# Graph-attention layer on one core: the set-up stage rebuilt and its orders changed

## What was changed

W's scale no longer comes from the largest absolute element (VectorE) but from sums of absolute values that ScalarE accumulates, and a gets a scale in the same way. W·a moves from PE (transposes of W, 32 fp32 matmuls) to 16 multiply-and-sum instructions on VectorE against a broadcast copy of a. The high halves of W move from GpSimd to VectorE. The transposes of h are split into halves straight from PSUM, with two PSUM places instead of one, and `rows_product` uses these halves, 6 fp16 matmuls for each batch instead of 2 in fp32. W is loaded before the later batches of x. The lists of PE, ScalarE and VectorE are reordered. Eight leading spaces are left out of each line.

```diff
-hT = e[:, 2:4, :]
-wT = rows16[:, 0].rearrange("p x n -> p (x n)").bitcast(F32).rearrange("p (q k) -> p q k", k=F)
-hT16_soon = rows16[:, 2].rearrange("p x n -> p (x n)").rearrange("p (b x k j) -> p b x k j", b=2, x=2, k=KC)
-hT16_late = wt[:, 3].rearrange("p x c i -> p (x c i)").rearrange("p (b x k j) -> p b x k j", b=2, x=2, k=KC)
+prod = e[:, 2:4, :].rearrange("p h n -> p (h n)").rearrange("p (c d) -> p c d", d=D)
+a_sb = rows16[:, 0].rearrange("p x n -> p (x n)").bitcast(F32).rearrange("p (h s d) -> p h s d", h=HEADS, s=2)
+hT16_places = [rows16[:, h].rearrange("p x n -> p (x n)").rearrange("p (b x k j) -> p b x k j", b=2, x=2, k=KC)
+               for h in (1, 2)]
...
-hT_ps = f_ps[:, 0:KC, :]
+hT_ps = [f_ps[:, KC * u:KC * (u + 1), :] for u in range(2)]
+rows_ps = [f_ps[0:2 * HEADS, k, :] for k in range(BATCHES)]
...
+size_ps = f_ps[:, 3, 0:2 * P].rearrange("p (u i) -> p u i", u=2)
+idle_ps = tp[:, 1, BANK:BANK + 2 * P]
...
-    sp.dma_start(a_rows[:, :], a.rearrange("h (q d) o -> (h q) (d o)", d=P)).then_inc(a_in, 16)
+    for f in range(KC):
+        sp.dma_start(w_sb[:, f, :], W_k[:, f, :]).then_inc(w_in[f], 16)
     for k in range(1, BATCHES):
-        if k == BATCHES - 1:
-            for f in range(KC):
-                sp.dma_start(w_sb[:, f, :], W_k[:, f, :]).then_inc(w_in[f], 16)
         sp.dma_start(x_sb[:, LB * k:LB * (k + 1), :], x_t[:, LB * k:LB * (k + 1), :]).then_inc(
             x_batch_in[k], 16)
+    sp.dma_start(a_sb.rearrange("p h s d -> p (h s d)"), a.rearrange("h d o -> o (h d)").to_broadcast(
+        [P, HEADS * 2 * D])).then_inc(a_in, 16)
...
-    pool.wait_ge(scale_step, 4)
-    nc.gpsimd.tensor_scalar(w16[:, 0], w_sb, w_scale[:, 0:1], None, ALU.mult).then_inc(w_hi_ready, 1)
...
+    def spread_sizes():
+        pe.wait_ge(size_ready, KC + 1)
+        for f in range(KC):
+            pe.matmul(size_ps[:, 0, :], size[:, f:f + 1].to_broadcast([P, P]), ident[:, :],
+                      start=(f == 0), stop=(f == KC - 1))
+        pe.matmul(size_ps[:, 1, :], size[:, KC:KC + 1].to_broadcast([P, P]), ident[:, :],
+                  start=True, stop=True).then_inc(size_spread, 1)
     def transpose_h(k):
         pe.wait_ge(h_ready, k + 1)
-        wait(pe, hT_ready, k)
+        if k == 1:
+            pe.wait_ge(scale_step, 1)
+        wait(pe, hT_split, k - 1)
         for f in range(KC):
             for b in range(LB):
-                last = pe.transpose(hT_ps[:, f, b * P:(b + 1) * P], h_sb[:, LB * k + b, f * P:(f + 1) * P],
-                                    ident[:, :])
+                last = pe.transpose(hT_ps[k % 2][:, f, b * P:(b + 1) * P],
+                                    h_sb[:, LB * k + b, f * P:(f + 1) * P], ident[:, :])
         last.then_inc(hT_in_psum, 1)
     def rows_product(k):
-        pe.wait_ge(hT_ready, k + 1)
-        pe.wait_ge(wa_ready, 1)
-        wait(pe, rows_ready, k - 1)
-        for f in range(KC):
-            last = pe.matmul(rows_ps[k % 2], wa[:, f, :], hT[:, f, COLS * k:COLS * (k + 1)],
-                             start=(f == 0), stop=(f == KC - 1))
+        pe.wait_ge(hT_split, BATCHES - 1 if k < 2 else BATCHES)
+        pe.wait_ge(wa_split, 1)
+        passes = [(f, y, z) for y, z in ((0, 0), (1, 0), (0, 1)) for f in range(KC)]
+        for n, (f, y, z) in enumerate(passes):
+            last = pe.matmul(rows_ps[k], wa16[:, z, f, :], hT16(k, y)[:, f, :],
+                             start=(n == 0), stop=(n == len(passes) - 1))
         last.then_inc(rows_in_psum, 1)
...
-    def h_times_w(t):
+    def h_times_w(t, parts):
...
     pe.wait_ge(ident_ready, 1)
-    stay_busy(44)
-    transpose_w(0)
-    transpose_w(1)
-    transpose_a()
+    stay_busy(50)
+    spread_sizes()
     transpose_h(0)
-    pe.wait_ge(w_max_ready, 1)
-    pe.matmul(w_max_ps, w_max[:, :].to_broadcast([P, P]), ident[:, :], start=True,
-              stop=True).then_inc(w_max_spread, 1)
-    pe.wait_ge(scale_step, 1)
-    stay_busy(10)
-    w_times_a()
-    transpose_h(1)
-    h_times_w(0)
+    stay_busy(16)
+    for part in whole:
+        h_times_w(0, (part,))
+        h_times_w(1, (part,))
+        if part == (1, 0):
+            transpose_h(1)
+    for t in range(2, 5):
+        h_times_w(t, whole)
     transpose_h(2)
-    rows_product(0)
-    rows_product(1)
+    h_times_w(5, whole)
+    h_times_w(6, whole)
     transpose_h(3)
-    h_times_w(1)
-    rows_product(2)
-    rows_product(3)
-    h_times_w(2)
+    for k in range(BATCHES):
+        rows_product(k)
+    h_times_w(7, whole)
+    h_times_w(8, whole)
     transpose_src()
-    for t in range(3, TILES):
-        h_times_w(t)
-    for t in range(TILES):
+    for t in range(9, TILES):
+        h_times_w(t, whole)
+    weighted_sum(0, 0)
+    weighted_sum(0, 1)
+    transpose_head(0)
+    weighted_sum(0, 2)
+    weighted_sum(0, 3)
+    for t in range(1, TILES):
...
-    def copy_hT(k):
...
+    def add_up_w(f):
+        act.wait_ge(w_in[f], 16)
+        nc.scalar.activation(prod[:, LB * f:LB * (f + 1), :].rearrange("p c d -> p (c d)"), w_sb[:, f, :], ACT.Abs,
+                             accum_out=size[:, f:f + 1]).then_inc(size_ready, 1)
+    def add_up_a():
+        act.wait_ge(a_part_in, 16)
+        nc.scalar.activation(a_size[:, :], a_part[:, :], ACT.Abs,
+                             accum_out=size[:, KC:KC + 1]).then_inc(size_ready, 1)
+    def hi_hT(k):
         act.wait_ge(hT_in_psum, k + 1)
-        nc.scalar.copy(hT[:, :, COLS * k:COLS * (k + 1)],
-                       hT_ps).then_inc(hT_ready, 1)
+        nc.scalar.copy(hT16(k, 0), hT_ps[k % 2]).then_inc(hT_hi_ready, 1)
     def copy_rows(k):
         act.wait_ge(rows_in_psum, k + 1)
-        nc.scalar.mul(rows[:, COLS * k:COLS * (k + 1)], rows_ps[k % 2], 1.0 / H_SCALE).then_inc(rows_ready, 1)
-    def copy_wT(half):
...
-    def copy_aT():
...
-    def copy_wa():
...
+        act.wait_ge(scale_step, 5)
+        nc.scalar.mul(rows[:, COLS * k:COLS * (k + 1)], rows_ps[k], rows_unit[0:2 * HEADS, 0:1]).then_inc(rows_ready, 1)
...
+        if t == 0 and h == 2:
+            act.wait_ge(group_in_tp, TILES)
         nc.scalar.activation(rows16[:, h, 0], e[:, h, :], ACT.Copy, scale=W_SCALE).then_inc(hi_of_rows[h], 1)
+    act.dma_start(a_part[:, :], a.rearrange("h d o -> (h d o)").rearrange("(p q) -> p q", p=P)).then_inc(
+        a_part_in, 16)
+    add_up_a()
     root(0)
+    add_up_w(0)
+    add_up_w(1)
+    normalise(0)
     root(1)
-    normalise(0)
+    hi_hT(0)
+    normalise(1)
+    hi_ht(0)
     root(2)
-    copy_wT(0)
-    normalise(1)
+    hi_hT(1)
     root(3)
-    copy_wT(1)
-    copy_aT()
-    copy_hT(0)
-    copy_wa()
+    hi_ht(1)
+    hi_ht(2)
     normalise(2)
-    copy_hT(1)
+    hi_ht(3)
+    hi_ht(4)
     normalise(3)
-    hi_ht(0)
-    copy_hT(2)
+    hi_ht(5)
+    hi_hT(2)
+    hi_hT(3)
     copy_rows(0)
     copy_rows(1)
-    copy_hT(3)
-    hi_ht(1)
+    hi_ht(6)
     copy_rows(2)
     copy_rows(3)
+    hi_ht(7)
     act.wait_ge(std_ready, BATCHES)
     nc.scalar.activation(warm[:, :], std[:, 0:1], ACT.Exp)
-    hi_ht(2)
-    hi_ht(3)
+    hi_ht(8)
     leaky(0, 0)
-    hi_ht(4)
+    hi_ht(9)
     leaky(0, 1)
-    hi_ht(5)
     exp(0, 0)
-    hi_ht(6)
+    hi_ht(10)
+    hi_rows(0, 0)
+    hi_ht(11)
     leaky(0, 2)
-    hi_ht(7)
-    hi_rows(0, 0)
-    hi_ht(8)
+    hi_ht(12)
     exp(0, 1)
-    hi_ht(9)
+    hi_ht(13)
+    hi_rows(0, 1)
+    exp(0, 2)
+    hi_ht(14)
     leaky(0, 3)
-    hi_ht(10)
-    hi_rows(0, 1)
-    hi_ht(11)
-    exp(0, 2)
-    hi_ht(12)
-    hi_ht(13)
     hi_rows(0, 2)
-    hi_ht(14)
     hi_ht(15)
     leaky(1, 0)
     exp(0, 3)
     for t in range(1, TILES):
         leaky(t, 1)
         exp(t, 0)
+        if t == 1:
+            leaky(t, 2)
         hi_head(t - 1)
-        leaky(t, 2)
+        if t > 1:
+            leaky(t, 2)
         exp(t, 1)
         hi_rows(t, 1)
         leaky(t, 3)
...
-    def hi_hT(k):
-        dve.wait_ge(hT_ready, k + 1 if k < 2 else BATCHES)
-        nc.vector.tensor_copy(hT16(k, 0), hT[:, :, COLS * k:COLS * (k + 1)]).then_inc(hT_hi_ready, 1)
     def lo_hT(k):
         dve.wait_ge(hT_hi_ready, k + 1)
-        nc.vector.tensor_tensor(hT16(k, 1), hT[:, :, COLS * k:COLS * (k + 1)], hT16(k, 0),
-                                ALU.subtract).then_inc(hT_split, 1)
-    def find_w_max():
...
+        nc.vector.tensor_tensor(hT16(k, 1), hT_ps[k % 2], hT16(k, 0), ALU.subtract).then_inc(hT_split, 1)
+    def hi_w():
+        dve.wait_ge(scale_step, 4)
+        nc.vector.tensor_scalar(w16[:, 0], w_sb, w_scale, None, ALU.mult).then_inc(w_hi_ready, 1)
     def lo_w():
         dve.wait_ge(w_hi_ready, 1)
-        nc.vector.scalar_tensor_tensor(w16[:, 1], w_sb, w_scale[:, 0:1], w16[:, 0],
-                                       ALU.mult, ALU.subtract).then_inc(w_split, 1)
+        nc.vector.scalar_tensor_tensor(w16[:, 1], w_sb, w_scale, w16[:, 0], ALU.mult,
+                                       ALU.subtract).then_inc(w_split, 1)
+    def w_times_a(k):
+        dve.wait_ge(a_in, 16)
```

(200 more changed lines are left out.)

## What the kernel has to compute

```python
# x (2048, 256), adj (2048, 2048), W (256, 4*256), a (4, 512, 1), all float32
h = jnp.maximum(_layernorm(x, axis=-1), 0.0)
ht = (h @ W).reshape(N, 4, 256).transpose(1, 0, 2)
src = jnp.einsum('hnd,hd->hn', ht, a[:, :256, 0])
dst = jnp.einsum('hnd,hd->hn', ht, a[:, 256:, 0])
e = jax.nn.leaky_relu(src[:, :, None] + dst[:, None, :], 0.01) + adj[None]
att = jax.nn.softmax(e, axis=-1)
h_prime = jnp.einsum('hij,hjd->hid', att, ht)
return x + h_prime.mean(axis=0)
```

## Baseline

| | |
|---|---|
| median of 3 runs | 458.36 us (457.49 to 460.07) |
| profiled execution, its own time | 459.91 us |
| its span | 458.1 us |
| PE busy | 440.0 us (96%) |
| VectorE (DVE) busy | 382.5 us (83%) |
| ScalarE (ACT) busy | 377.2 us (82%) |
| GpSimd (POOL) busy | 6.1 us (1%) |
| DMA queue 1, share of 16 engines | 81.5% |

### Profiler output for the unedited kernel

The page is one execution under the profiler, slowest core; times in us unless marked ns, Lnnn a source line. Parts: engine busy times, 40 slices in busy tenths (PEclk is TensorE's granted clock), DMA queues, the critical chain, the costliest instruction groups (busy, mean ns, idle before and its releaser), DMA issues.

```text
span 458.1 us, 8623 instructions
## 1 busy us (share of the span) xinstructions
PE 440.0 (96%) x3689; PEld 370.2 (81%) x3689; DVE 382.5 (83%) x404; ACT 377.2 (82%) x308; POOL 6.1 (1%) x7
## 2 busy tenths in 40 slices
PE   6589989999999999999999999999999999999997
PEld 4474433398989898989898989898989898989896
DVE  4843588769999999989898989898989898989720
ACT  1345599689999999898989898989898989898610
POOL 0400000000000000000000000000000000000000
PEclk9858999999999999999999999999999999999999
DMA  8200344499999999989999999998999999998910
GB/s 279 112 1 1 162 207 92 93 214 206 224 183 231 179 238 192 225 167 224 173 229 175 226 161 225 157 240 177 229 152 216 170 245 174 218 164 137 162 47 12
DMA packets 209686, 79.25 MB, mean 173 GB/s; under 512 B 200656, under 2 KB 206816, under 8 KB 207088
## 3 DMA queue, kind: packets, MB, share of 16 engines
q1 hardware_dynamic: 209648, 78.70, 81.5%
HBM read 26.22 MB, written 2.13 MB: 62 GB/s over the span
## 4 chain that ended last, share of the span: by engine, by line
PE 90%; DVE 4%; ACT 2%; DMA 2%; issue 1%; SPq 1%
PE f_ps L341 73%; PE tp L320 6%; PE tp L309 6%; DMA e<-in_L_gnn_W_dram 2%; PE f_ps L285 2%; PE f_ps L267 2%; DVE e L609 2%; ACT e L437 1%; PE f_ps L276 1%; DVE ht L585 1%; DVE var_eps L547 1%; PE tp L253 1%; DVE rows L628 0%; DVE stats L542 0%; ACT ht L423 0%
## 5 line engine op out<-in xcount | busy, mean ns | idle before, releaser
L341 PE MATMUL f_ps<-ht,wt 128*128 128x256 f16 x3072 | 338.1, 273 | 0.0
L341 PEld LDWEIGHTS f_ps<-ht,wt 128*128 128x128 f16 x3072 | 300.6, 98 | 34.8
L609 DVE CUSTOM_DVE_ANT_0 e<-e,adj_sb 128x2048 f32<-128x2048 f32 x64 | 146.2, 2284 | 7.3 <-DMA adj_sb<-in_adj_dram 3.6
L445 ACT ACTIVATE e<-e,neg_max 128x2048 f32<-128x2048 f32 x64 | 127.4, 1991 | 1.4 <-DVE neg_max L609 1.4
L437 ACT ACTIVATE e<-dst_rows,src_col 128x2048 f32<-128x2048 f32 x64 | 127.5, 1991 | 0.4 <-DMA dst_rows<-dst_dram 0.4
L628 DVE SCALAR_TENSOR_TENSOR rows<-e,rows 128x2048 f16<-128x2048 f32 x48 | 110.0, 2291 | 17.5 <-ACT rows L459 16.9
L459 ACT ACTIVATE rows<-e 128x2048 f16<-128x2048 f32 x33 | 63.0, 1910 | 0.9
L453 ACT ACTIVATE wt<-tp 128x1024 f16<-128x1024 f32 x32 | 30.9, 1017 | 22.7 <-PE tp L320 22.7
L616 DVE SCALAR_TENSOR_TENSOR wt<-tp,wt 128x1024 f16<-128x1024 f32 x32 | 37.6, 1217 | 6.1 <-ACT wt L453 6.1
L648 DVE SCALAR_TENSOR_TENSOR x_out<-f_ps,row_inv,x_out 128x256 f32<-128x256 f32 x64 | 30.6, 478 | 11.9 <-PE f_ps L341 11.8
L320 PE MATMUL tp<-ident,e 128*128 128x128 f32 x256 | 30.6, 273 | 0.0
(11 more groups left out here) (54 smaller groups left out, 120.5 us busy)
## 6 DMA issues: line engine op xcount, KB each, us to landing
adj_sb<-in_adj_dram SPq DMA_DIRECT2D x16, 1024.0 KB, 5.9
dst_rows<-dst_dram SPq DMA_DIRECT2D x4, 1024.0 KB, 9.3
x_out<-in_x_dram SPq DMA_DIRECT2D x16, 128.0 KB, 2.8
out_dram<-x_out SPq DMA_DIRECT2D x16, 128.0 KB, 2.5
wt<-in_x_dram SPq DMA_DIRECT2D x3, 512.0 KB, 6.5
wt<-rows SPq DMA_TRANSPOSE x96, 4.6
e<-in_L_gnn_W_dram SPq DMA_DIRECT2D x2, 512.0 KB, 7.7
wt<-in_x_dram SPq DMA_DIRECT2D x1, 384.0 KB, 3.7
```

The source lines that it names most:

```text
L341: last = pe.matmul(f_ps[:, h, 0:D], weights(t, h)[:, w_part, c, :], ht[:, ht_part, c, h * D:(h + 1) * D], start=(c == 0 and w_part == ht_p ...
L445: nc.scalar.activation(e[:, h, :], e[:, h, :], ACT.Exp, bias=neg_max[:, h:h + 1], scale=-1.0, accum_out=row_sum[:, t % 2, h:h + 1]).then_i ...
L609: nc.vector.tensor_tensor_reduce(e[:, h, :], e[:, h, :], adj_sb[:, t % 2, :], -1.0, FLT_MAX, ALU.add, ALU.min, neg_max[:, h:h + 1]).then_i ...
```

## A guess before measuring

PE was taken to bound the main steps, which begin once the last `ht` has left PSUM; starting them 12 to 14 us earlier, less stalls, saves about 11.5 us, giving 447 us, range 441 to 453.5.

## Timing with the edit

Change in run time: -3.3%.

| | before | after |
|---|---|---|
| median, 4 runs each | 459.02 us (457.49 to 460.07) | 443.99 us (442.95 to 444.91) |
| ratio to before | | 0.9674, 95% interval 0.9633 to 0.9716 |
| profiled execution's own time, its span | 459.91, 458.1 us | 443.15, 441.4 us |

The change makes the kernel 3.3% faster, 15.0 us by the medians and 16.7 us by the two profiled spans. The spans show more, as the four executions of the kernel after fall in two pairs: at a mean granted clock of 1.0 they took 442.95 and 443.15 us, at 0.996 and 0.992 they took 444.83 and 444.91. The profiled one is of the first pair.

The account below looks back on a forecast made before the run.

Parts of the forecast that it names:

- The start at 16 to 18 us: Set-up: first `h_times_w`, needing only W's scale, high half and first batch of h, starts at 16 to 18 us, not 33.2.
- The state when the first score work begins: Set-up: five `ht` tiles out by 35 us, last rows at 46, first `leaky` about 52, nine high halves done.
- It paces the new set-up: Set-up: VectorE sets the pace, taking on 1.2 us for W's high half and 6.5 us for 16 multiply-and-sums.
- ScalarE as the limit from there: From the first `leaky`: ScalarE limits, with 27 us of high halves, `leaky`, `exp` and `hi_rows` left, ending at 79 us.
- The last `ht` is out at about 82.5: End of set-up: after ScalarE's 79 us and VectorE's 25 us with waits, the last `ht` leaves PSUM at about 82.5 us.
- stalls: Tight set-up chain: stalls give back some of the 12 to 14 us saved, leaving about 11.5.
- The landmark: Start of the main steps: first `transpose_head` moves from 97.1 us to no sooner than 83 to 85.
- The way to the other side: Set-up: PE idles at low clock, nine tiles take 4.55 us, not 2.75; 16 us more, about 463; slower: chance 0.05.

## Review

### Why the prediction was right, and which of its steps were not

**The main cause.** The kernel went from 459.02 to 443.99 us because the way to the first product of h with W was cleared: it starts at 15.1 us instead of 33.2, and 14.9 of these 18.1 us are still there when the last low half of `ht` is out. ScalarE stands idle 18.1 us less up to that point and VectorE 13.6 us less; the largest part is that ScalarE waits 2.1 us instead of 14.9 for VectorE's variances, from which it takes the roots. The main steps, 22.71 us each, did not change. Two moves behind this were shown by themselves. Moving W's high half from GpSimd to VectorE gave 2.8 us in the old kernel, and taking it back cost 4.5 us in the new one. Moving W times a off PE as well made the 2.8 us 6.8, with a start at 23.0 us. In the new kernel, delaying only the start by 6.2 us cost 4.8 us.

**The other 8 us.** They are found from the side of the new kernel only. Its start is 7.8 us earlier than the 23.0 us of the kernel with those two moves; at the measured 4.8 us for 6.2, an estimate gives 6.0 us. Taking the second PSUM place away cost 4.1 us, and making the rows product as long as before cost 1.1 us, within the error. These overlap (their sum is 11.2), so how the 8 us divide stays open. The scale from sums on ScalarE, W's earlier load and the split straight from PSUM, all of which lie ahead of the first product or beside it, were not tried one by one: that they make the early start is argued, not shown. The new order, put into the old kernel together with the two moves, gave nothing (ratio 0.9854 against 0.9852).

**The start at 16 to 18 us** came at 15.1, 0.9 us ahead of that span. The forecast named the transposes and the product of W with a as the cause, but not GpSimd: beside its 5.44 us a small VectorE instruction had taken 3.82 us, and 0.17 once W's high half was off GpSimd.

**The state when the first score work begins** (five tiles by 35 us, rows at 46, `leaky` at 52, nine high halves): 33.7, 44.7 and 50.9 us, and nine. Right, with each a little early.

**"It paces the new set-up"**, of VectorE with 6.5 us more for W times a, was right only for the front. From 9.8 to 23.4 us the chain of waits stays on VectorE, 13.1 of 13.7 us busy. For W times a it failed: the 16 instructions took 5.6 us, and leaving them out changed nothing (ratio 0.9671 against 0.9674). VectorE still had 19.0 us idle in set-up; the 5.6 us lie in waits for tiles.

**ScalarE as the limit from there**, 27 us of work, was right: it took 25.65 us (50.91 to 76.56), and ScalarE was busy for 25.52 of them.

**"The last `ht` is out at about 82.5"** is the mis-sized term: 79.5 us. The 3.0 us are 1.1 from the earlier `leaky`, 1.4 from ScalarE's shorter stretch and 0.5 from its end to the last low half (3.0 us, where 3.5 had been allowed). That this equals the miss of the whole forecast, 447 against 443.99, is partly luck. The forecast also took off up to 2.5 us for stalls, of which the profiled execution shows none. It left out that PE would have 45 of the first head's 48 matmuls done by then, and not 23, so that the profiled span fell by 16.7 us and not 14.9. Two of the four executions lost some 1.8 us again at a lower clock, and the kernel before measured 459.02 us beside the new one, not 458.36.

**The landmark**, the first `transpose_head`, was read at 83 to 85 us and came at 85.2, but it misled: in the new order a second head's sum of 5.2 us stands in front of it. Read alone it says 12.0 us saved. The same block of the last step, where the order is the same, says 16.8 us:

```profile
437.72 1.91 PE L320 MATMUL tp<-ident,e 128*128 128x128 f32 x16
...
420.88 1.91 PE L306 MATMUL tp<-ident,e 128*128 128x128 f32 x16
```

Putting the transposes back before the second sum gave 0.9677, no difference, so the move itself earned nothing.

**The way to the other side**, tiles at 4.55 us each at the low clock, did not come. It was the old set-up that ran there: granted clock 0.66 from 20 to 40 us before, 1.00 after. Before, PE had stood 6.2 us idle ahead of W times a. In variants of the new kernel the lower clock did appear behind idle time of PE: with GpSimd back it was 4.06 us idle, and 16 matmuls took 5.30 us instead of 3.61. It is not certain behind every wait: PE waits 2.34 us for the last `ht`, and the 51 matmuls behind it took 5.74 us in the changed kernel's profile and 7.41 where the first product was delayed. That a PE gone idle drops to 1.2 GHz is what the Trainium skill says in "TensorE: Matmul & The Clock Gate", section "What's actually happening"; the drops in these rows agree in direction.

### What to carry to other kernels

Measure a set-up stage by the instant at which the engine that bounds the main loop has finished the same piece of it. Here that is the first head's sum: it ended at 97.3 us before and at an estimated 80.1 after (79.57, where its last three matmuls start, and 0.5 us for them), 17.2 us, where the span fell by 16.7. A block whose place in the order changes is no landmark (12.0 us), and neither is the last input alone (14.9 us), as PE can have more or less of the sum behind it by then. Reordering alone moved 11.0 us of tiles from behind the first score work to in front of it and saved nothing, while each 1 us by which the first product of the new kernel was delayed cost about 0.8 us. An instruction that the chain of waits names can still be free, if what it holds up was ready only a little later: take it out before pricing it. Here 16 instructions of VectorE, 8 of them on the chain with 2.8 us, cost nothing that could be measured.

### What was not expected of the hardware

```profile
17.67 1.39 DVE L542 BATCH_NORM_STATS2 stats<-wt 128x6 f32<-128x256 f32 x4
17.85 5.44 POOL L244 TENSOR_SCALAR adj_sb<-e,w_scale 128x2048 f16<-128x2048 f32 x1 [16.41 <-DVE w_scale L603]
19.09 0.38 DVE L545 BATCH_NORM_AGGREGATE mean_var<-stats 128x2 f32<-128x6 f32 x4
19.50 3.82 DVE L547 TENSOR_SCALAR var_eps<-mean_var 128x4 f32<-128x4 f32 x1
```

The Trainium skill, in "SBUF — State Buffer", section "Who interferes with whom", has VectorE block when it needs the port pair that a GpSimd instruction holds, and pass with one SBUF input outside the two-port modes; it counts `tensor_scalar` among the operations that can enter these modes. The rows fit that rule: the instructions held are `tensor_scalar` and one `tensor_tensor` with two inputs, and the statistics, with one input, passed. That the statistics are outside the two-port modes is not shown separately. They differ in one point. The Trainium skill has the pair held "for the whole instruction", but with W's high half put back on GpSimd the two-input instruction was through at 16.52 us, 1.7 us before GpSimd ended (18.23), while the one behind it waited to the end (18.25).
